# GpSimd's order in a transformer kernel: squares behind the cross terms, their sum behind the second normalisation, two products first

**Trace summary.** One profiled execution on the slowest core, in us unless ns is written; L12 is line 12 of the kernel. 1 busy time (PEld: TensorE's weight loads), 2 busy tenths in 40 slices (PEclk: granted clock), 3 DMA queues, 4 the chain that ended last, 5 costly groups with the idle time before them and its releaser, 6 DMA issues.

```text
span 457.8 us, 6110 instructions
## 1 busy us (share of the span) xinstructions
PE 352.5 (77%) x1436; PEld 195.6 (43%) x1436; DVE 380.6 (83%) x1067; ACT 367.2 (80%) x594; POOL 354.0 (77%) x369
## 2 busy tenths in 40 slices
PE   0575585887879697878788797969787878877775
PEld 0232132352627263444436262725345453635445
DVE  7945877989899898989898989989888989898622
ACT  1497979898989898889889898989889898955340
POOL 3849499889797979798997979797979899795100
PEclk9997998999999999999999999999999999999997
DMA  4273202020202040201102040202020030200001
GB/s 129 71 183 125 69 17 54 0 69 0 72 0 71 0 92 2 63 7 23 48 1 71 0 93 1 70 0 69 1 53 18 17 77 0 71 1 24 0 24 46
DMA packets 10853, 19.81 MB, mean 43 GB/s; under 512 B 1815, under 2 KB 7100, under 8 KB 10818
## 3 DMA queue, kind: packets, MB, share of 16 engines
q1 hardware_dynamic: 10818, 19.43, 16.8%
HBM read 4.74 MB, written 1.05 MB: 13 GB/s over the span
## 4 chain that ended last, share of the span: by engine, by line
ACT 38%; PE 20%; DVE 17%; issue 9%; POOL 3%; ACTq 1%; DVEq 0%; POOLq 0%
ACT normed L586 10%; PE ps_rot L437 9%; DVE triple L880 8%; ACT quat L640 5%; PE ps_rot L455 4%; ACT quat L557 4%; ACT L640 4%; ACT L557 4%; ACT turns L632 3%; ACT frac L636 3%; DVE stats L733 3%; ACT hidden L557 2%; DVE ps_c L853 2%; PE ps_out L488 2%; PE ps_rot L385 2%
## 5 line engine op out<-in xcount | busy, mean ns | idle before, releaser
L455 PE MATMUL ps_rot<-h,w_fc 128*128 128x512 f32 x128 | 66.7, 624 | 24.9 <-ACT h L557 23.2
L488 PEld LDWEIGHTS ps_out<-w_mlp,hidden 128*128 128x128 f32 x512 | 61.1, 196 | 4.8 <-issue 4.3
L488 PE MATMUL ps_out<-w_mlp,hidden 128*128 128x128 f32 x512 | 61.1, 279 | 0.0
L557 ACT ACTIVATE hidden<-ps_rot,par_all 128x512 f32<-128x512 f32 x64 | 43.3, 680 | 18.3 <-PE ps_rot L455 18.2
L437 PE MATMUL ps_rot<-h,w_qkv 128*128 128x512 f32 x96 | 53.6, 674 | 4.6 <-ACT h L557 4.2
L444 PE MATMUL ps_rot<-h_diff,w_qkv 128*128 128x512 f32 x96 | 48.6, 612 | 6.0 <-ACT quat L557 3.2
L385 PE MATMUL ps_rot<-const,normed 128*128 128x128 f32 x128 | 21.4, 293 | 39.4 <-ACT normed L586 39.4
L586 ACT ACTIVATE normed<-x_stream,shift,rstd 128x128 f32<-128x128 f32 x112 | 45.9, 482 | 4.8 <-POOL shift L1017 4.6
L1009 POOL TENSOR_TENSOR var_eps<-meanvar,eps_tile 128x4 f32<-128x4 f32 x36 | 7.3, 204 | 52.5 <-DVE meanvar L737 47.5
L557 ACT ACTIVATE quat<-ps_rot,par_all 128x512 f32<-128x512 f32 x48 | 32.9, 686 | 15.3 <-PE ps_rot L437 15.2
L476 PE MATMUL ps_spec<-triple,neg_hartley 128*128 128x512 f32 x96 | 44.7, 602 | 0.0
(11 more groups left out here) (134 smaller groups left out, 983.2 us busy)
## 6 DMA issues: line engine op xcount, KB each, us to landing
quat<-quat SPq DMA_DIRECT2D x16, 720.0 KB
x_in<-in_L_attn_x_dram SPq DMA_DIRECT2D x4, 256.0 KB, 4.3
w_fc<-in_L_attn_fc_w_dram SPq DMA_DIRECT2D x4, 256.0 KB, 6.5
x_stream<-x_norm SPq DMA_DIRECT2D x4, 256.0 KB, 4.7
out_dram<-result SPq DMA_DIRECT2D x4, 256.0 KB, 2.3
w_qkv_raw<-in_L_attn_attn_w_dram SPq DMA_DIRECT2D x1, 768.0 KB, 4.8
quat<-quat SPq DMA_DIRECT2D x16, 48.0 KB
const<-shape_constants_dram SPq DMA_DIRECT2D x1, 400.0 KB, 3.4
```

The lines of the kernel that those rows point to most:

```text
L455: pe.matmul(bank(name, n), w_fc[:, k * P:(k + 1) * P], h2[:, :], start=True, stop=True).then_inc(s[name + "_ps"], 1)
L488: last = pe.matmul(ps_out[:, i * E:(i + 1) * E], lhs(k, i), w, start=False, stop=(k == len(pieces) - 1), skip_group_check=True)
L557: act.activation(dst, src, func, **how).then_inc(s[name + "_sb"], 1)
```

**Timings so far.**

| | us |
|---|---|
| time, median of 3 runs (457.8 to 461.9) | 458.38 |
| the profiled execution's own time | 459.61 |
| its span | 457.8 |
| VectorE (DVE) busy | 380.6 (83%) |
| ScalarE (ACT) busy | 367.2 (80%) |
| GpSimd (POOL) busy | 354.0 (77%) |
| TensorE (PE) busy | 352.5 (77%) |
| longest shares of the chain that ended last | ACT 38%, PE 20%, DVE 17%, POOL 3% |

**Task.**

```python
def _to_quaternion(x):
    p1 = jnp.diff(x, axis=1, prepend=x[:, :1])
    p2 = jnp.roll(x, 1, axis=2)
    p3 = jnp.cos(x)
    return jnp.stack([x, p1, p2, p3], axis=-1)

def _hamilton(a, b):
    ...
    return jnp.stack([a0 * b0 - a1 * b1 - a2 * b2 - a3 * b3, a0 * b1 + a1 * b0 + a2 * b3 - a3 * b2, a0 * b2 - a1 * b3 + a2 * b0 + a3 * b1, a0 * b3 + a1 * b2 - a2 * b1 + a3 * b0], axis=-1)

def _attention(x, aw, ab, pw, pb):
    ...
    qk = _hamilton(_to_quaternion(q), _to_quaternion(k))
    qkv_p = _hamilton(qk, _to_quaternion(v))
    f = jnp.fft.fftn(qkv_p.astype(jnp.complex64), axes=(-3, -2))
    out = jnp.fft.ifftn(f * _spectral_filter(S), axes=(-3, -2)).real
    a = out[..., 0] * (1.0 + 0.1 * _modulation(S))
    return a.reshape(B, S, E) @ pw + pb

def _layer(x, p):
    x = x + _attention(_layernorm(x, ln1w, ln1b), aw, ab, pw, pb)
    h = _layernorm(x, ln2w, ln2b)
    h = jax.nn.gelu(h @ fw + fb, approximate=False) @ mw + mb
    return x + h
```

**Modification.** GpSimd's list of steps is put in another order, and three steps are cut in two. `square_23` runs right behind `cross_terms` in the same slot, one lag earlier than before, and the addition of its two squares becomes `sum_23`, behind `rstd_2`. A new step `rolled_first` at the head of the slot takes the first product of `times_b0` and the first product of `cross_1b`; it waits for the rolled copies and for two k tiles, not for the cosine or q's difference. The same operations on the same data are done. The waits that keep a tile from being overwritten go with the operations.

```diff
+            def rolled_first(n):
+
+                a, b = pair(n)
+                pool.wait_ge(s[f"rolled{n.par}"], n.pairs(32, 32))
+                for j in ("k_sb", "kd_sb"):
+                    pool.wait_ge(s[j], n.through())
+                if not n.static or n.k:
+                    pool.wait_ge(s["c23b_r"], n.through(1))
+                    pool.wait_ge(s["crossed"], n.through(1))
+                tt(prod_20[:, 0], a[:, 2], b[:, 0], ALU.mult)
+                tt(cross_b[:, 0], a[:, 2], b[:, 1], ALU.mult)
+
             def times_b0(n):
                 a, b = pair(n)
-                ready(n, "c23b_r")
-                tt(prod_20[:, 0], a[:, 2], b[:, 0], ALU.mult)
+                ready(n)
                 tt(prod_20[:, 1], a[:, 3], b[:, 0], ALU.mult).then_inc(s["p20_r"], 1)
 
             def square_23(n):
                 a, b = pair(n)
-                ready(n, "c0_made")
+                ready(n, "sq23_r")
                 tt(square23[:, 0], a[:, 2], b[:, 2], ALU.mult)
                 tt(square23[:, 1], a[:, 3], b[:, 3], ALU.mult).then_inc(s["sq23_raw"], 1)
+
+            def sum_23(n):
                 pool.wait_ge(s["sq23_raw"], n.through())
+                if not n.static or n.k:
+                    pool.wait_ge(s["c0_made"], n.through(1))
                 tt(sum23[:, :], square23[:, 0], square23[:, 1], ALU.add).then_inc(s["sq23_r"], 1)
...
             def cross_1b(n):
                 a, b = pair(n)
                 ready(n)
-                if not n.static or n.k:
-                    pool.wait_ge(s["crossed"], n.through(1))
-                tt(cross_b[:, 0], a[:, 2], b[:, 1], ALU.mult)
                 tt(cross_b[:, 1], a[:, 3], b[:, 1], ALU.mult).then_inc(s["crossb_r"], 1)
...
             def slot(at):
-                at(2, square_23)
+                at(3, rolled_first)
                 at(3, product_23)
                 at(0, rstd_1)
                 at(3, times_b0)
...
                 at(3, cross_1b)
                 at(4, difference)
                 at(3, cross_terms)
+                at(3, square_23)
                 at(2, rstd_2)
+                at(3, sum_23)
```

**After the run.** The kernel now needs 3.3% less time.

With the new order the kernel takes 444.45 us (median of 4 runs, 444.25 to 444.79) against 458.82 us for the kernel before in the same comparison (4 runs, 457.8 to 461.9): ratio 0.967, 95% interval 0.963 to 0.971. It is faster by 14.4 us.

The account below looks back on a forecast made before the run. No engine is full; a loop through all of them binds, slots repeating about every 24.9 us. About 1 us a slot, 12.8 us, plus a little in uneven first slots: 13 us off 458.4, predicting 445 us, range 438 to 454.

Parts of the forecast that it names:

- ScalarE's idle time, 12.8 us: Steady slots: of VectorE's 17.9 us only what ScalarE also idles returns, about 1 us a slot, 12.8 us.
- The squares fit into the gap: GpSimd, between last cross term (215.23) and second normalisation's scalars (217.40): with earlier cross terms, squares end before VectorE's statistics.
- even the old order of ends costs it no more than 0.1 to 0.2 us: ScalarE's second normalisation: squares behind the old cross terms, ending by about 217.8, delay it at most 0.1 to 0.2 us.
- about 0.3 us: ScalarE's second normalisation starts at 219.71, this long after its scalars on GpSimd.
- slower rival: Second square's collision follows into the gap: scalars 1.9 us late, ScalarE 1.6 a slot, about 467 us; slower by over 1%: 0.07.
- A term that was seen only as a risk: GpSimd's second square takes 2.79 us where the first takes 1.27, which looks like a collision with VectorE.

**Why the prediction was right, and where a step of it was not.**

**The main cause.** The kernel is 14.4 us faster (458.8 to 444.4 us), for the most part because GpSimd's sum of the two squares ends 4.05 us earlier against ScalarE's second normalisation, and so VectorE's subtraction of that sum no longer waits for it: 17.9 us of such waits became 0.9. The triple product behind it on VectorE, and ScalarE's next step, which idled 12.8 us in all for that product, follow. A slot, one round of every engine's list, lasts 23.69 us instead of 24.82. Only the first 1.15 us of the 4.05 count; then the subtraction starts straight behind the operation ahead of it on VectorE.

**The size, 13 us predicted and 14.4 measured.** It was taken from ScalarE's idle time, 12.8 us, not from VectorE's 17.9 us, since only what both engines idle comes back. The traces bear that term out: the last subtraction starts at 408.24 us instead of 420.84, 12.6 us earlier. The prediction had no term for what follows the last slot, where the two traces differ by another 2.7 us: in the execution of the kernel before, TensorE's granted clock fell to 0.50 there, and 32 matmuls took 5.11 us instead of 3.73. This isn't tied to the order: a run with the new order and the sum computed twice has the same stretch at 5.12 us, and a run of the old order of squares and sum, with the two products moved, has it at 3.73. How much of the 14.4 us it makes up is open, since it can't be read for the executions without a trace.

**The squares fit into the gap.** The prediction said that they end before the statistics from VectorE arrive once the cross terms end earlier. They did: in the changed kernel the scalars of the second normalisation still wait 0.66 us for the statistics.

**A step that failed: "even the old order of ends costs it no more than 0.1 to 0.2 us".** The prediction had the squares end at 217.8 us with the old cross terms, 0.4 us behind the start of the scalars, and took off the "about 0.3 us" by which ScalarE starts behind them. That reading was too small: the last scalar ends at 219.24 in the row below and ScalarE starts at 219.71, 0.47 us later, which would leave no cost at all. The failure lies elsewhere.

```profile
219.04 0.20 POOL L1017 TENSOR_TENSOR shift<-zeros,mean_rstd 128x4 f32<-128x4 f32 x1
```

The step held the gap of the slow slots against squares that would shorten the slots; in a shorter slot the gap is smaller. With the squares moved but the two products left in place, the kernel took 466.5 us, 1.4% slower than before: the scalars began only behind the squares, one of them ran into VectorE's operation over three tiles and took 1.53 us instead of 0.20, and ScalarE waited 2.24 us. By difference, 1.33 us of that wait is the collision and some 0.9 us the squares that did not fit (an estimate from this one slot). The sum came early enough in that run, with 1.1 us of waits for it; it was the scalars that came late, and the two early products are what makes the room. Those two alone gave 457.2 us against 459.7, with the waits for the sum as before (17.5 us).

The prediction's slower rival named 467 us, close to these 466.5, but for another reason: the second square was to take its 2.79 us in the gap. It took 1.28 there, and the scalars collided. That the number fits is chance.

**A term that was seen only as a risk.** The prediction took the second square's 2.79 us for a collision with VectorE and used it for the slower rival alone. It was enough by itself to cause the wait: with VectorE's three-tile operation (128x1536 elements, it prepares the cosines) taking its second input from PSUM, and GpSimd's order untouched, the square took 1.28 us, the sum ended 1.5 us earlier and the kernel took 445.9 us. (The cosines come out as zero in that run.) The new order is enough by itself as well: with the sum computed twice in it, the real sum ran into that operation and took 2.80 us, ended 3.57 us behind the normalisation, ahead of the 3.84 us at which the subtraction is free, and the kernel took 444.4 us. So there are two ways to the same end, and the change takes both: the squares leave the stretch in which that operation runs, and the sum stands right behind the scalars. The gain can't be divided between them, since each alone reaches the 1.15 us that could be gained.

**The rival "the time follows GpSimd's busy time"**, which fell by 13.9 us with the change, is excluded: with the sum computed twice GpSimd was busy for 372.1 us, more than the 354.0 before the change, and the kernel took 444.4 us.

On the collision the Trainium skill ("SBUF — State Buffer", section "Who interferes with whom") says that a VectorE instruction with two SBUF inputs contends with a GpSimd instruction that reads SBUF. The Trainium skill says on the same page, in the section "SBUF: two separate sides", that whichever of the two starts first has the shared pair of ports for its whole length while the other blocks fully. The traces agree: GpSimd's 1.27 us became 2.79 where VectorE had both inputs in SBUF, and stayed at 1.28 where one input was in PSUM.

**What to carry to other kernels.**

An engine's gap belongs to the slots as they are now: work put there must still fit when the slots get shorter, and other work has to leave the path in front of the gap if it doesn't. An operation that takes twice its usual time in the same place of every slot is worth a look at what its neighbour does then; moving it, or changing where the neighbour reads, can give the same gain as a new order. Busy time that falls by as much as the kernel gains proves nothing; adding it back elsewhere tells.

**What the hardware showed that was not expected.**

Even a very small GpSimd operation can be held until a VectorE operation ends. With the squares moved and the two products left in place, the multiplication of 128x4 elements took 1.53 us instead of 0.20, and it ended at 227.42 us, just behind VectorE's three-tile operation (225.62 to 227.36). It is not listed as a wait in the trace; the time stands in the instruction's own duration. The other direction shows as well: the same VectorE operation takes 1.74 us in that slot, where it starts during one of GpSimd's 128x4 operations, and 2.21 us in the changed kernel, where it starts during a 128x512 operation of 1.28 us.

The early products wait for the DMA of the rolled copies (25.6 us in 15 waits); the prediction named no such wait. It lies off the path, as far as the time shows: in the run with the sum done twice it was 10.2 us in 2 waits, at the same time of the kernel.
